# Distance attention of a decoder: scores of two heads in two row halves, query norms from three bf16 pieces, one query projection a pair of heads, row sums inverted on VectorE

## The chip, the cores and the metric

The kernel runs as one program on one core of a Trainium2 chip. The metric is the device time of one execution in microseconds (us), read as the median of several runs; lower is better. Engines are named as the profile names them: PE is TensorE (PEld its weight loads), DVE is VectorE, ACT is ScalarE, POOL is GpSimd, and SP issues most DMAs.

## What is computed

The reference is a decoder of two layers over x of 4 x 512 x 128 in fp32. The change touches only the first block, an attention by distance with 16 heads of 64:

```python
P = X @ W_in + b_in                      # 16 heads x (Q, K, V, G), 64 columns each
d2 = q2[..., :, None] + k2[..., None, :] - 2.0 * qk      # q2, k2: squared norms
W = jnp.power(EPS + jnp.sqrt(jnp.maximum(d2, 0.0)), -2)  # EPS = 1e-4
W = W / (EPS + jnp.sum(W, axis=-1, keepdims=True))
A = jnp.einsum('hbts,hbse->hbte', W, V)
H = G * A                                # then H @ W_out + b_out, added to x
```

Behind it come a cross attention, a mixture of experts with its own attention, a windowed attention, a second cross attention and a quantized feed-forward, all unchanged here.

## The kernel before

The distance attention is the first stage. It has 32 units (`UNITS`): four batches times eight pairs of heads (`PAIRS`). A unit u holds two heads, 512 queries and 512 keys in four key tiles of 128 (kt). Every engine runs a program written out by hand in its own order, and semaphores tie the engines together. What one iteration u of TensorE's loop holds, in this order:

- `scores(u)`: eight products S, one for each head and key tile, 128 x 512 fp32 each. The 128 contracted rows of one head are 64 rows of keys against -2(q + bias) and 64 rows of ones against (q + bias) squared, so one full-height product gives q2 - 2qk. For that `project_queries` projects each head's queries twice, into both halves of a 128-row result (QA and QB).
- `project_keys(u + 1)`: K and V of the next unit.
- `weighted_values(u - 1)`: PV, the weights of the unit before times its values (column halves for the two heads), and RS, the row sums of its weights (ones times the sums that GpSimd prepared).
- `project_queries(u + 1)` (QA, QB and the gates G), `key_norms(u + 1)` (k2) and `out_piece(u - 2)` (the output projection of gated values).

VectorE evacuates: `guard` takes each S, adds k2 and clamps it, eight times a unit, into D; `evacuate_keys`, `evacuate_queries` and `evacuate_gates` take the projections; `gated` multiplies PV by the gates that were divided by the row sums. ScalarE turns D into weights in place by `root` (Sqrt) and `weights` (Ln, Exp with scale -2), in two halves of 2048 elements, with two table loads a unit; it also squares the queries (`squares`) and inverts the row sums by Ln and Exp (`row_sums`). GpSimd adds the weights over key tiles (`sum_weights`) and multiplies the gates by the inverse (`scale_gates`). D has two buffers, unit parity choosing one.

PSUM has 8 banks. `psum_jobs` lists every result in TensorE's order, and `place_jobs` gives each the next bank of its pool in turn; a result waits until the result that had its bank was read. Before the change all results of a unit, PV and RS included, turn through pool "A" of seven banks.

## Time and profile before

| | us |
|---|---|
| median of three runs | 1385.69 |
| lowest, highest | 1381.74, 1387.22 |
| profiled execution, its own time | 1387.55 |
| its span, first to last instruction | 1385.7 |

The profile is of one execution. It gives busy time by engine, groups of instructions, the timeline, the waits, and the chain of work that ended last: from the last instruction back to what released it, step by step. Lines such as L1854 are lines of the kernel. L1854 is a score product S, L2216 a `guard`, L1863 PV, L1869 RS, L1843 k2, L1880 an output piece, L1896 a score product of the cross attention that falls into this stage once a batch, L2227 `gated`, L2352 and L2364 GpSimd's first sum and its gate product, L2028, L2036 and L2044 ScalarE's Sqrt, Ln and Exp. An fp32 product stands as two MATMUL records. The stage runs from 23.07 us to about 600 us.

### The profile page before, as it was taken

How to read it: one execution, taken by the hardware profiler on the slowest of the kernel's cores; microseconds unless marked ns; L12 is line 12 of the kernel's file. 1: busy time of each engine (PE TensorE's matmuls, PEld its weight loads, DVE VectorE, ACT ScalarE, POOL GpSimd, SP SyncE). 2: the span in 40 equal slices, each digit the busy share in tenths (PEclk: the TensorE clock that was granted, in tenths of full speed). 3: DMA queues.
4: the chain of work that ended last, by engine and by line, in shares of the span. 5: the costliest groups of instructions: out<-in, count | busy, mean ns of one | idle time of the engine just before them, and what ended most of it. 6: DMA issues, size and time to landing. Idle time of an engine off the chain costs nothing.

```text
span 1385.7 us, 17134 instructions
## 1 busy us (share of the span) xinstructions
PE 1263.2 (91%) x6134; PEld 697.4 (50%) x6134; DVE 987.1 (71%) x1816; ACT 929.9 (67%) x1200; POOL 507.5 (37%) x359
## 2 busy tenths in 40 slices
PE   6999999999999999988888888999899999977666
PEld 3455544444554445423222225777666776853444
DVE  7777777667777677657889882456468767758895
ACT  3999999999999998945677764455455445523321
POOL 2444444444444444754556430233200000025333
PEclk9999999999999999977999997999999999989777
DMA  8200000000000000100000000000100000000000
GB/s 178 61 1 1 0 0 1 0 0 1 1 1 0 0 1 1 62 1 16 1 0 1 2 0 1 0 1 1 57 1 1 1 0 1 1 1 1 0 8 23
DMA packets 27711, 15.01 MB, mean 11 GB/s; under 512 B 16638, under 2 KB 26476, under 8 KB 27500
## 3 DMA queue, kind: packets, MB, share of 16 engines
q1 hardware_dynamic: 27628, 13.92, 3.8%
q8 instruction: 50, 0.82, 0.2%
q14 instruction: 33, 0.27, 0.1%
HBM read 12.86 MB, written 1.05 MB: 10 GB/s over the span
## 4 chain that ended last, share of the span: by engine, by line
PE 78%; DVE 12%; issue 5%; POOL 2%; ACT 2%; DMA 0%; POOLq 0%; SPq 0%; ACTq 0%; DVEq 0%
PE PS L1854 16%; PE PS L1863 8%; DVE ARENA L977 5%; PE PS L850 4%; PE PS L1835 4%; PE PS L1169 4%; PE PS L833 4%; PE PS L754 3%; PE PS L1177 2%; PE PS L705 2%; PE PS L1200 2%; PE PS L721 2%; PE PS L1880 2%; PE PS L1192 2%; PE PS L1823 2%
## 5 line engine op out<-in xcount | busy, mean ns | idle before, releaser
L2216 DVE TENSOR_SCALAR ARENA<-PS,ARENA 128x512 f32<-128x512 f32 x256 | 189.9, 749 | 57.2 <-PE PS L1854 38.6
L1854 PE MATMUL PS<-ARENA 128*128 128x512 f32 x512 | 227.4, 597 | 3.1 <-issue 2.3
L2352 POOL TENSOR_TENSOR ARENA<-ARENA 128x1024 f32<-128x1024 f32 x64 | 151.0, 2360 | 126.6 <-ACT ARENA L2044 122.0
L977 DVE TENSOR_REDUCE ARENA<-PS 128x1 f32<-128x512 f32 x256 | 161.0, 681 | 32.5 <-PE PS L721 32.1
L895 ACT ACTIVATE ARENA<-PS 128x1024 f32<-128x1024 f32 x128 | 128.3, 1025 | 49.7 <-PE PS L740 49.6
L1854 PEld LDWEIGHTS PS<-ARENA 128*128 128x128 f32 x512 | 95.6, 191 | 115.1 <-issue 112.4
L2028 ACT ACTIVATE ARENA<-ARENA 128x2048 f32<-128x2048 f32 x64 | 122.2, 1911 | 33.6 <-DVE ARENA L2216 33.2
L2036 ACT ACTIVATE ARENA<-ARENA,consts_sb 128x2048 f32<-128x2048 f32 x64 | 127.7, 1996 | 0.4
L1863 PE MATMUL PS<-ARENA 128*64 128x512 f32 x512 | 118.4, 605 | 0.9 <-DVE ARENA L2216 0.9
L2044 ACT ACTIVATE ARENA<-ARENA 128x2048 f32<-128x2048 f32 x64 | 118.3, 1896 | 0.0
L2194 DVE TENSOR_SCALAR ARENA<-PS,BT 64x512 f32<-64x512 f32 x64 | 48.0, 749 | 79.2 <-PE PS L1835 75.6
L2364 POOL TENSOR_TENSOR ARENA<-ARENA 128x512 f32<-128x512 f32 x32 | 40.7, 1271 | 165.5 <-ACT ARENA L2055 165.4
L1128 POOL TENSOR_TENSOR ARENA<-ARENA 128x512 f32<-128x512 f32 x32 | 40.6, 1268 | 140.4 <-DVE ARENA L1086 140.2
L721 PE MATMUL PS<-ARENA 32*128 32x512 bf16 x256 | 73.2, 409 | 20.6 <-DVE ARENA L977 15.2
L2357 POOL TENSOR_TENSOR ARENA<-ARENA 128x512 f32<-128x512 f32 x64 | 81.4, 1272 | 5.0
L754 PE MATMUL PS<-ARENA 128*32 128x512 f32 x512 | 72.4, 638 | 11.4 <-issue 10.4
L1561 POOL TENSOR_TENSOR X<-X,W 128x512 f32<-128x512 f32 x4 | 5.1, 1267 | 205.4 <-DVE Y L2158 205.4
L928 ACT ACTIVATE ARENA<-PS,BN 128x512 f32<-128x512 f32 x64 | 43.1, 687 | 52.1 <-PE PS L833 52.1
L721 PEld LDWEIGHTS PS<-ARENA 32*128 32x128 bf16 x256 | 18.1, 92 | 102.1 <-DVE ARENA L977 65.6
L850 PEld LDWEIGHTS PS<-W,ARENA 128*128 128x128 f32 x512 | 61.7, 192 | 13.4 <-issue 12.9
L1863 PEld LDWEIGHTS PS<-ARENA 128*64 128x64 f32 x512 | 34.5, 138 | 61.3 <-issue 57.7
L1835 PE MATMUL PS<-XT,WQ 128*128 128x512 f32 x128 | 63.3, 617 | 0.0
(258 smaller groups left out, 2595.3 us busy)
## 6 DMA issues: line engine op xcount, KB each, us to landing
ARENA<-in_window_bias_dram SPq DMA_DIRECT2D x1, 1536.0 KB, 6.7
WKVG<-in_L_attn_W_in_dram SPq DMA_DIRECT2D x3, 448.0 KB, 6.9
X<-in_x_dram SPq DMA_DIRECT2D x4, 256.0 KB, 5.0
W<-in_L_ffn_w_dram SPq DMA_DIRECT2D x1, 1024.0 KB
out_dram<-X SPq DMA_DIRECT2D x4, 256.0 KB, 2.2
WQ<-in_L_attn_W_in_dram SPq DMA_DIRECT2D x2, 448.0 KB, 8.4
BV<-in_L_attn_b_in_dram SPq DMA_DIRECT2D x1, 512.0 KB, 6.5
Wout<-in_L_attn_W_out_dram SPq DMA_DIRECT2D x1, 512.0 KB, 4.7
```

Of the source, the lines that this page charges most:

```text
L721: done(pe.matmul(begin(("cS", n, j)), STK[r, w % 4, 0, t * P:(t + 1) * P], STK[r, w % 4, 1, :], start=True, stop=True), ("cS", n, j))
L850: mm = pe.matmul(o[:, t * P:(t + 1) * P], H1[:, i % 2, c, t * P:(t + 1) * P], W2[:, e, c, :], start=c == 0, stop=c == 1)
L895: act.activation(PT[m % PT_SLOTS], bank(("cP", m)), ACT.Exp, scale=0.5).then_inc(sem("c_exp"), 1)
L977: dve.tensor_reduce(NMX[:, w % 2, t, h:h + 1], bank(("cS", n, j)), AX.X, ALU.max, negate=True).then_inc(sem("c_max"), 1)
L1835: done(pe.matmul(o, w, XT[:, b], start=True, stop=True), (key, u))
L1854: done(pe.matmul(o, SK[:, hd, kt * P:(kt + 1) * P], MQ[:, hd, :], start=True, stop=True), ("S", u, c))
L1863: mm = pe.matmul(o[hd * 64:hd * 64 + 64, :], VA[:, u % 3, kt, hd * 64:hd * 64 + 64], D[:, u % 2, hd, kt, :], start=kt == 0, stop=kt == QT - 1)
L2028: act.activation(d, d, ACT.Sqrt).then_inc(sem("rooted"), 1)
L2036: act.activation(d, d, ACT.Ln, bias=const("eps_w")).then_inc(sem("logged"), 1)
L2044: act.activation(d, d, ACT.Exp, scale=-2.0).then_inc(sem("w_ready"), 1)
L2216: dve.tensor_scalar(D[:, u % 2, hd, kt, :], bank(("S", u, c)), K2[:, u % 2, kt, hd:hd + 1], 1e-30, ALU.add, ALU.max).then_inc(sem("guarded ...
L2352: pool.tensor_tensor(WPAIR, D[:, u % 2, hd, 0:2], D[:, u % 2, hd, 2:4], ALU.add).then_inc(sem("w_paired"), 1)
```

## The change

- One query projection a pair (Q) replaces QA and QB, with a single 128 x 512 product for both heads. Keys and queries of a pair now lie in one 128-row tile each, head 0 in rows 0 to 63 and head 1 in rows 64 to 127, with two buffers.
- Each score product contracts 64 rows, head 0 in the upper row half of the array and head 1 in the lower. The query norm comes into the same bank first, by a product of 32 rows in bf16: three rows hold the norm split into three bf16 pieces, PIECES has ones there and zeros in the other 29.
- The norms: VectorE squares the queries into QSQ, TensorE sums them over each head's rows (`query_norms`, q2), VectorE scales the result into QX, and GpSimd splits it in four instructions (`split_norms`).
- ScalarE loses `squares` and `row_sums`. VectorE inverts the row sums by one RECIPROCAL of 128 x 512 (`inverse`), between the fourth and fifth guard; EPS comes into RS by two small products.
- Keys and queries are projected two units ahead, V and G one unit ahead. RS of unit u - 2 now stands between the two halves of S(u), and `gated(u - 2)` behind the eighth guard of u. PV has a bank of its own (pool "PV"), pool "A" has six. The weights of u - 1 still enter PV in iteration u.
- D is ordered by key tile and then head; GpSimd sums it in three additions of 128 x 1024 where it had two of 1024 and two of 512 elements, and its gate product of u stands behind the sums and the split.

```diff
-POOLS = {"all": range(BANKS), "A": range(0, 7), "out0": range(7, 8), "cS": range(0, 3), "cV4": range(3, 4), "cP": range(4, 8)}
+POOLS = {"all": range(BANKS), "A": range(0, 6), "PV": range(6, 7), "out0": range(7, 8), "cS": range(0, 3), "cV4": range(3, 4), "cP": range(4, 8)}
...
+            def query_norms(u):
+
+                pe.wait_ge(sem("qsq"), u + 1)
+                o = begin(("q2", u))
+                done(pe.matmul(o, const("pairsum"), QSQ, start=True, stop=True), ("q2", u))
...
-            def scores(u):
-                pe.wait_ge(sem("mq_scaled"), 2 * u + 2)
-                pe.wait_ge(sem("mq_squared"), 2 * u + 2)
-                pe.wait_ge(sem("k_sb"), 2 * u + 2)
-                for c in range(8):
-                    hd, kt = divmod(c, QT)
-                    o = begin(("S", u, c))
-                    done(pe.matmul(o, SK[:, hd, kt * P:(kt + 1) * P], MQ[:, hd, :], start=True, stop=True),
+            def scores(u, half):
+
+                if half == 0:
+                    pe.wait_ge(sem("q_stack"), u + 1)
+                    pe.wait_ge(sem("mq_scaled"), u + 1)
+                    pe.wait_ge(sem("k_sb"), u + 1)
+                banks = {}
+                for c in range(4 * half, 4 * half + 4):
+                    g = slice(32 * (2 * (c % 2) + c // 2 % 2), 32 * (2 * (c % 2) + c // 2 % 2) + 32)
+                    banks[c] = begin(("S", u, c))
+                    pe.matmul(banks[c], PIECES[g, :], STKQ[g, u % 2, :], start=True, stop=False)
+                for c in range(4 * half, 4 * half + 4):
+                    kt, hd = divmod(c, 2)
+                    r = slice(64 * hd, 64 * hd + 64)
+                    done(pe.matmul(banks[c], SK[r, u % 2, kt * P:(kt + 1) * P], MQ[r, u % 2, :], start=False, stop=True),
                          ("S", u, c))
...
+            def row_sums(u):
+                pe.wait_ge(sem("w_summed"), u + 1)
                 o = begin(("RS", u))
                 for hd in range(2):
+                    pe.matmul(o[hd * 64:hd * 64 + 64, :], EPSW[0:32, :], PIECES[0:32, 0:1].to_broadcast([32, S]),
+                              start=True, stop=False)
+                for hd in range(2):
                     mm = pe.matmul(o[hd * 64:hd * 64 + 64, :], const("ones")[:, 0:64], WSUM[:, u % 2, hd, :],
-                                   start=True, stop=True)
+                                   start=False, stop=True)
                 done(mm, ("RS", u))
...
-                scores(u)
+                scores(u, 0)
+                if u >= 2:
+                    row_sums(u - 2)
+                scores(u, 1)
                 if u == 0:
-                    pe.wait_ge(sem("win_in"), 16 * 5)
+                    pe.wait_ge(sem("win_in"), 16 * 4)
+                    project_pair(1)
+                    query_norms(1)
+                    key_norms(1)
+                if u + 2 < UNITS:
+                    project_pair(u + 2)
                 if u + 1 < UNITS:
-                    project_keys(u + 1)
+                    project_values_and_gates(u + 1)
                 if u >= 1:
                     weighted_values(u - 1)
-                if u + 1 < UNITS:
-                    project_queries(u + 1)
-                    key_norms(u + 1)
+                if u + 2 < UNITS:
+                    query_norms(u + 2)
+                    key_norms(u + 2)
...
-            def row_sums(u):
-
-                full(act, ("RS", u))
-                if u >= 1:
-                    act.wait_ge(sem("rs_inv"), u)
-                act.activation(LR, bank(("RS", u)), ACT.Ln, bias=const("eps_w")).then_inc(sem("rs_log"), 1)
-                act.wait_ge(sem("rs_log"), u + 1)
-                if u >= 1:
-                    act.wait_ge(sem("gr"), u)
-                act.activation(RR, LR, ACT.Exp, scale=-1.0).then_inc(sem("rs_inv"), 1)
...
+            def evacuate_pair(u):
 
                 p = u % PAIRS
                 full(dve, ("K", u))
+                dve.tensor_scalar(SK[:, u % 2, :], bank(("K", u)), BKP[:, p:p + 1], None, ALU.add
+                                  ).then_inc(sem("k_sb"), 1)
+                full(dve, ("Q", u))
+                dve.tensor_scalar(MQ[:, u % 2, :], bank(("Q", u)), BQP[:, p:p + 1], -2.0, ALU.add, ALU.mult
+                                  ).then_inc(sem("mq_scaled"), 1)
+                dve.wait_ge(sem("k_sb"), u + 1)
+                dve.tensor_tensor(KSQ, SK[:, u % 2, :], SK[:, u % 2, :], ALU.mult).then_inc(sem("ksq"), 1)
+                dve.wait_ge(sem("mq_scaled"), u + 1)
+                dve.scalar_tensor_tensor(out=QSQ, in0=bank(("Q", u)), scalar=BQP[:, p:p + 1], in1=MQ[:, u % 2, :],
+                                         op0=ALU.add, op1=ALU.mult).then_inc(sem("qsq"), 1)
...
+                dve.tensor_scalar(QX, bank(("q2", u)), -0.5, None, ALU.mult).then_inc(sem("q2_sb"), 1)
...
+            def inverse(u):
+
+                full(dve, ("RS", u))
+                if u >= 1:
+                    dve.wait_ge(sem("gr"), u)
+                dve.reciprocal(RR, bank(("RS", u))).then_inc(sem("rs_inv"), 1)
...
                 for c in range(4):
-                    if c == 0 and u >= 2:
-                        full(dve, ("RS", u - 2))
                     guard(u, c)
+                if u >= 2:
+                    inverse(u - 2)
                 for c in range(4, 8):
                     guard(u, c)
+                if u >= 2:
+                    gated(u - 2)
+                if u == 0:
+                    evacuate_pair(1)
+                    query_norms(1)
+                    key_norms(1)
+                if u + 2 < UNITS:
+                    evacuate_pair(u + 2)
                 if u + 1 < UNITS:
-                    evacuate_keys(u + 1)
-                    evacuate_queries(u + 1)
-                if 1 <= u < UNITS - 1:
-                    gated(u - 1)
-                if u + 1 < UNITS:
+                    evacuate_values(u + 1)
                     evacuate_gates(u + 1)
-                    key_norms(u + 1)
+                if u + 2 < UNITS:
+                    query_norms(u + 2)
+                    key_norms(u + 2)
...
+                pool.tensor_tensor(WSUM[:, u % 2], D[:, u % 2, 0], D[:, u % 2, 1], ALU.add).then_inc(sem("w_paired"), 1)
...
+                pool.tensor_tensor(WPAIR, D[:, u % 2, 2], D[:, u % 2, 3], ALU.add).then_inc(sem("w_paired"), 1)
...
+                pool.tensor_tensor(WSUM[:, u % 2], WSUM[:, u % 2], WPAIR, ALU.add).then_inc(sem("w_summed"), 1)
+            def split_norms(u):
...
+                pool.tensor_scalar(HIQ, QX, const("piece_drops_high"), 0.0, ALU.mult, ALU.add).then_inc(sem("q_high"), 1)
...
+                pool.tensor_tensor(R1Q, QX, HIQ, ALU.subtract).then_inc(sem("q_rest"), 1)
...
+                pool.tensor_scalar(MIDQ, R1Q, const("piece_drops_mid"), 0.0, ALU.mult, ALU.add).then_inc(sem("q_mid"), 1)
...
+                pool.tensor_tensor(STKQ[:, u % 2], R1Q, MIDQ, ALU.subtract).then_inc(sem("q_stack"), 1)
...
-                if u >= 1:
-                    scale_gates(u - 1)
                 sum_weights(u)
+                if u + 3 < UNITS:
+                    split_norms(u + 3)
                 if u in (29, 30):
                     stack(pool, u - 29)
-            scale_gates(UNITS - 1)
+                scale_gates(u)
```

On TensorE, a whole stretch of one iteration of the first stage before the change, behind the scores: K, V, PV, RS, the two query projections, G and k2. The names in brackets are the semaphores that a row waits for.

```order
L1823 MATMUL PS<-XT,WKVG 128x512 [waits guarded]
L1826 MATMUL PS<-WKVG,XT 128x128 [waits guarded]
L1826 MATMUL PS<-WKVG,XT 128x128 x3
L1863 MATMUL PS<-ARENA 64x512 [waits guarded,v_sb,w_ready]
L1863 MATMUL PS<-ARENA 64x512 x7
L1869 MATMUL PS<-ARENA,consts_sb 64x512 [waits guarded,w_summed]
L1869 MATMUL PS<-ARENA,consts_sb 64x512
L1835 MATMUL PS<-XT,WQ 128x512 [waits guarded] x2
L1837 MATMUL PS<-XT,WKVG 128x512 [waits guarded]
L1843 MATMUL PS<-consts_sb,ARENA 128x128 [waits ksq,k_sb]
L1843 MATMUL PS<-consts_sb,ARENA 128x128 x3
```

The same stretch now, behind the scores. L1865 and L1868 are K and Q, L1874 V, L1878 G, L1918 PV, L1884 q2 and L1890 k2; two output rows follow, and then the next scores.

```order
L1865 MATMUL PS<-XT,WKVG 128x512 [waits guarded]
L1868 MATMUL PS<-XT,WQ 128x512 [waits rs_inv]
L1874 MATMUL PS<-WKVG,XT 128x128 [waits guarded]
L1874 MATMUL PS<-WKVG,XT 128x128 x3
L1878 MATMUL PS<-XT,WKVG 128x512 [waits guarded]
L1918 MATMUL PS<-ARENA 64x512 [waits w_ready,h_done,v_sb]
L1918 MATMUL PS<-ARENA 64x512 x3
L1918 MATMUL PS<-ARENA 64x512 [waits w_ready]
L1918 MATMUL PS<-ARENA 64x512 x3
L1884 MATMUL PS<-Y,consts_sb 128x512 [waits guarded,qsq]
L1890 MATMUL PS<-consts_sb,ARENA 128x128 [waits guarded,ksq]
L1890 MATMUL PS<-consts_sb,ARENA 128x128 x3
```

K, Q, V and G now stand ahead of PV. Q waits for `rs_inv`, the reciprocal; PV waits for `h_done`, which the `gated` of the unit before it raises, since the two have the one bank; RS has moved up between the scores.

On VectorE, before: the last guards of a unit, keys, values and queries, and then `gated` (L2227).

```order
L2216 TENSOR_SCALAR ARENA<-PS,ARENA 128x512 [waits bank_full0]
L2216 TENSOR_SCALAR ARENA<-PS,ARENA 128x512 [waits bank_full1]
L2176 TENSOR_SCALAR ARENA<-PS,BT 64x512 [waits bank_full2]
L2176 TENSOR_SCALAR ARENA<-PS,BT 64x512
L2182 TENSOR_TENSOR ARENA<-ARENA 64x512 [waits k_sb]
L2182 TENSOR_TENSOR ARENA<-ARENA 64x512
L2184 TENSOR_TENSOR ARENA<-PS,BV 128x512 [waits bank_full3]
L2194 TENSOR_SCALAR ARENA<-PS,BT 64x512 [waits bank_full6]
L2194 TENSOR_SCALAR ARENA<-PS,BT 64x512 [waits bank_full0]
L2227 TENSOR_TENSOR ARENA<-PS,ARENA 128x512 [waits gr,bank_full4]
```

Now: L2271 is a guard, L2247 the reciprocal, L2282 `gated`, L2218 and L2221 the keys and queries of two units ahead.

```order
L2271 TENSOR_SCALAR ARENA<-PS,ARENA 128x512 [waits w_paired,bank_full4,bank_full6,k2_sb]
L2271 TENSOR_SCALAR ARENA<-PS,ARENA 128x512 [waits bank_full5]
L2271 TENSOR_SCALAR ARENA<-PS,ARENA 128x512 [waits bank_full0]
L2271 TENSOR_SCALAR ARENA<-PS,ARENA 128x512 [waits bank_full1]
L2247 RECIPROCAL ARENA<-PS 128x512 [waits gr,bank_full2]
L2271 TENSOR_SCALAR ARENA<-PS,ARENA 128x512 [waits bank_full3]
L2271 TENSOR_SCALAR ARENA<-PS,ARENA 128x512 [waits bank_full4]
L2271 TENSOR_SCALAR ARENA<-PS,ARENA 128x512 [waits bank_full5]
L2271 TENSOR_SCALAR ARENA<-PS,ARENA 128x512 [waits bank_full0]
L2282 TENSOR_TENSOR ARENA<-PS,ARENA 128x512 [waits gr,bank_full6]
L2218 TENSOR_SCALAR ARENA<-PS,BKP 128x512 [waits bank_full1]
L2221 TENSOR_SCALAR ARENA<-PS,BQP 128x512 [waits bank_full2]
```

The reciprocal has come between the guards, and `gated` stands ahead of all projections.

On GpSimd, one iteration before (L2364 is the gate product):

```order
L2364 TENSOR_TENSOR ARENA<-ARENA 128x512 [waits h_done,g_sb,rs_inv]
L2352 TENSOR_TENSOR ARENA<-ARENA 128x1024 [waits w_summed,w_ready]
L2357 TENSOR_TENSOR ARENA<-ARENA 128x512 [waits bank_full5,w_paired]
L2352 TENSOR_TENSOR ARENA<-ARENA 128x1024 [waits w_summed,w_ready]
L2357 TENSOR_TENSOR ARENA<-ARENA 128x512 [waits bank_full5,w_paired]
L2364 TENSOR_TENSOR ARENA<-ARENA 128x512 [waits h_done,g_sb,rs_inv]
```

And now (three sums, four rows of the split, and L2448, the gate product, last):

```order
L2448 TENSOR_TENSOR ARENA<-ARENA 128x512 [waits h_done,g_sb,rs_inv]
L2418 TENSOR_TENSOR ARENA<-ARENA 128x1024 [waits bank_full5,w_ready]
L2422 TENSOR_TENSOR ARENA<-ARENA 128x1024 [waits w_summed,w_ready]
L2424 TENSOR_TENSOR ARENA<-ARENA 128x1024 [waits w_paired]
L2431 TENSOR_SCALAR WQ<-ARENA,consts_sb 128x512 [waits q_rest,q2_sb]
L2435 TENSOR_TENSOR WQ<-ARENA,WQ 128x512 [waits q_stack,q_high]
L2437 TENSOR_SCALAR WQ<-WQ,consts_sb 128x512 [waits q_rest]
L2441 TENSOR_TENSOR ARENA<-WQ 128x512 [waits bank_full0,q_mid]
L2448 TENSOR_TENSOR ARENA<-ARENA 128x512 [waits h_done,g_sb,rs_inv]
```

The gate product of a unit is now ahead of the sums of the next unit and waits for the reciprocal.

## Rows read from the trace of the kernel before

**Rows 1.** Busy time by engine over most of the first stage.

```profile
core 0: us, PE busy (x) PEld busy (x) DVE busy (x) ACT busy (x) POOL busy (x), PEclk, DMA share, GB/s
55.50:582.36 526.86, 526.86 (x2054) 260.94 (x2052) 383.70 (x598) 492.99 (x375) 256.12 (x153) 1.00 0.00 1
```

**Rows 2.** Chain that ended last, 300 to 340 us: start, length, piece.

```profile
305.68 6.87 PE PS L1854 x16
...
314.30 3.58 PE PS L1863 x16
317.88 0.86 PE PS L1869 x4
...
321.51 0.89 PE PS L1843 x8
322.41 0.89 PE PS L1880 x8
323.30 0.97 PE PS L1896 x2
324.27 7.06 PE PS L1854 x16
```

**Rows 3.** Timeline at one unit's first score product: start, length.

```profile
305.52 7.03 PE L1854 MATMUL PS<-ARENA 128*128 128x512 f32 x16
...
306.68 6.66 DVE L2216 TENSOR_SCALAR ARENA<-PS,ARENA 128x512 f32<-128x512 f32 x8 [1.30 <-PE PS L1854]
```

**Rows 4.** Groups by line and shape, whole span: busy us, mean ns, idle before.

```profile
L2216 DVE TENSOR_SCALAR ARENA<-PS,ARENA 128x512 f32<-128x512 f32 x256 | 189.9, 749 | 57.2 <-PE PS L1854 38.6
L2227 DVE TENSOR_TENSOR ARENA<-PS,ARENA 128x512 f32<-128x512 f32 x32 | 22.1, 691 | 5.2 <-POOL ARENA L2364 1.5
L2352 POOL TENSOR_TENSOR ARENA<-ARENA 128x1024 f32<-128x1024 f32 x64 | 151.0, 2360 | 126.6 <-ACT ARENA L2044 122.0
L2364 POOL TENSOR_TENSOR ARENA<-ARENA 128x512 f32<-128x512 f32 x32 | 40.7, 1271 | 165.5 <-ACT ARENA L2055 165.4
L1100 POOL TENSOR_SCALAR ARENA<-ARENA,consts_sb 128x512 bf16<-128x512 f32 x32 | 22.2, 705 | 84.1 <-ACT ARENA L877 84.1
L2028 ACT ACTIVATE ARENA<-ARENA 128x2048 f32<-128x2048 f32 x64 | 122.2, 1911 | 33.6 <-DVE ARENA L2216 33.2
L2036 ACT ACTIVATE ARENA<-ARENA,consts_sb 128x2048 f32<-128x2048 f32 x64 | 127.7, 1996 | 0.4
L2044 ACT ACTIVATE ARENA<-ARENA 128x2048 f32<-128x2048 f32 x64 | 118.3, 1896 | 0.0
L2028 ACT ACT_TABLE_LOAD x32 | 41.1, 1283 | 0.6
```

**Rows 5.** Groups of VectorE's RECIPROCAL, by shape.

```profile
L1001 DVE RECIPROCAL ARENA<-PS 128x16 f32<-128x16 f32 x16 | 4.1, 256 | 16.4 <-PE PS L763 15.6
...
L1609 DVE RECIPROCAL ARENA<-ARENA 128x44 f32<-128x44 f32 x8 | 3.4, 428 | 0.3
...
L1340 DVE RECIPROCAL ARENA<-ARENA 128x8 f32<-128x8 f32 x4 | 0.8, 195 | 0.2 <-ACT ARENA L1254 0.2
```

**Rows 6.** Timeline of TensorE in the second stage, products on 32 rows each.

```profile
714.14 0.39 PE L721 MATMUL PS<-ARENA 32*128 32x512 bf16 x1
714.15 0.39 PE L740 MATMUL PS<-ARENA 32*128 32x512 bf16 x2
714.15 0.38 PE L721 MATMUL PS<-ARENA 32*128 32x512 bf16 x1
```

**Rows 7.** Busy time by engine before and in the clock's first fall.

```profile
30.00:38.00 8.00, 5.66 (x26) 3.54 (x25) 6.67 (x11) 6.90 (x6) 5.42 (x5) 1.00 0.61 155
38.00:46.00 8.00, 8.00 (x16) 3.29 (x16) 4.76 (x7) 7.97 (x5) 4.34 (x3) 0.79 0.54 155
```

**Rows 8.** Timeline of TensorE: first scores of units 1, 2 and 31.

```profile
37.76 3.08 PE L1854 MATMUL PS<-ARENA 128*128 128x512 f32 x4 [2.35 <-issue]
...
56.26 2.31 PE L1854 MATMUL PS<-ARENA 128*128 128x512 f32 x5
...
582.36 7.03 PE L1854 MATMUL PS<-ARENA 128*128 128x512 f32 x16
```

More of the change, by code:

```diff
@@ L1733, in _ @@
                                  .partition_broadcast(P)).then_inc(sem("bv_in"), 16)
-                for half in range(2):
-                    sp.dma_start(WQ[:, heads, half, :], w_in[:, 0, heads]).then_inc(sem(name), 16)
+                sp.dma_start(WQ[:, 0, heads], w_in[:, 0, heads]).then_inc(sem(name), 16)
                 for kind in range(3):
@@ L1976, in tail @@
                     weighted_values(UNITS - 1)
+                    row_sums(UNITS - 1)
                 if n == TAIL["out2"]:
@@ L2057, in cross_queries_out @@
+                for half in range(2):
+                    act.wait_ge(sem("logged"), 2 * u + half + 1)
+                    act.activation(chunk(u, half), chunk(u, half), ACT.Exp, scale=-2.0).then_inc(sem("w_ready"), 1)
             def cross_queries_out(b):
@@ L2073, in _ @@
                 xt_out(0, b)
-            act.wait_ge(sem("bias_cols"), 1)
-            squares(0)
             for u in range(UNITS):
```

230 lines of the change are left out of this document (130 added, 100 removed).

## The prediction

> **What bounds the kernel now.** I read the busy times of the first stage first, then the chain that ended last, then single timelines. From 55.5 to 582.4 us TensorE is busy without a gap (526.86 of 526.86 us) at the full granted clock, 1.00, which is the 2.4 GHz level; ScalarE is busy for 493, VectorE for 384 and GpSimd for 256 [rows 1]. The chain in this stretch is TensorE alone. From one unit's scores at 305.68 to the next at 324.27 it takes 18.59 us, of which 0.97 is a cross-attention product that comes once a batch [rows 2]: a plain unit takes **17.62 us**. So TensorE's work is the limit, ScalarE comes next, VectorE has a quarter of its time free. Everything outside this stage keeps its code but for the hand-over into the second stage.
>
> **What the change takes from TensorE.** An fp32 product of 512 columns costs 0.86 us (16 records of scores in 6.87) [rows 2]. Eight scores fall from 6.87 to 3.44 if the two row halves run at once. For that the trace has only near relatives: products on different 32-row groups start within 0.01 us of each other, each 0.39 long [rows 6], and PV, whose heads use two column halves, does 16 records in 3.58 us, two for each 0.43 [rows 2]. The norm pieces add two groups of four such 32-row products, some 0.22 each; one of QA and QB goes (0.86) and q2 comes (0.86); the small EPS products add 0.2. Each change of the array's division seems to cost something: 3.58 for PV is 0.14 over eight times 0.43. A unit now has about nine changes in place of two, so 1 more. TensorE's own work is then 17.6 - 3.4 + 0.4 + 0.2 + 1.0 = **15.8 us a unit**. ScalarE keeps two each of Sqrt, Ln, Exp and table load: 2 x (1.911 + 1.996 + 1.896 + 1.283) = 14.2 us [rows 4]. If nothing else bound, the kernel would gain 1.8 us a unit.
>
> **What it adds to VectorE, and the ring that this closes.** The RECIPROCAL of 128 x 512 is not in the trace. The shapes that are: 8 elements 195 ns, 16 from PSUM 256, 44 at 428 [rows 5]. From 16 to 44 that is 6.14 ns an element, from 8 to 44 it is 6.47; carried on from 44 to 512 they give 3.30 and 3.46 us. I take **3.35 us**. The bound from below is the cost of any other 128 x 512 pass, 0.69 as for `gated` [rows 4], if the slope held only for short rows.
>
> The Trainium skill (VectorE: DVE Perf Modes, "Walkthrough", first fixed budget) says that the reciprocal is an iterative divide with a repeat count of 8; at the 0.96 GHz of its specifications that is an estimate of 8.33 ns an element and 4.3 us. By it the ring below would be 0.95 us longer and the time 1436. The rows give less than that, and the sum goes by the rows.
>
> The new order makes a ring of waits. PV(u-1) has to wait for `gated(u-2)`, since both PV results now use one bank; `gated(u-2)` is behind the eighth guard of u on VectorE; that is behind the reciprocal, which is behind guards 1 to 4; these need the scores of u; and the scores of u+1 stand on TensorE behind PV(u-1), q2, k2 and the output piece. Once round, from the start of S(u) to the start of S(u+1):
>
> - scores to first guard: 306.68 - 305.52 = 1.16 us [rows 3], plus 0.22 for the four norm pieces ahead, plus two changes of division at about 0.15: 1.7
> - guards 1 to 4, 4 x 0.749 [rows 4]: 3.0 (scores come faster, one each 0.43, so VectorE is never short; RS ends at about 3.5, before guard 4 at 4.7)
> - reciprocal: 3.35
> - guards 5 to 8: 3.0
> - `gated`: 0.69 [rows 4]; hand-over with the weight load, 0.1
> - PV 3.58; q2 0.86 and 0.2 for the change back; k2 0.89; output piece 0.89 [rows 2]
>
> Sum **18.25 us**. Bounds: changes of division free, 17.7; reciprocal at 3.46 and changes at 0.2, 18.6. So the ring, not TensorE's 15.8 us of work, sets the unit, and it is as long as the unit of before or a little longer. TensorE then stands idle twice a unit: ahead of Q, which waits for the reciprocal's bank, and ahead of PV.
>
> **What is hidden by the ring, and by how much.** VectorE: 8 x 0.749 guards, 3.35, and nine passes over 128 x 512 or nearly (K, Q, two squares, V, G, QX, `gated`) at 0.69 to 0.75, k2 0.15: about 15.2 us, so 3 us free; behind `gated` it has 2.9 us for K, Q and the squares, ready 0.7 before PV ends, so q2 does not wait. GpSimd: three sums 3 x 2.36, a split of two scalings (0.705) and two differences (1.27, as the gate product), 3.95, and the gate product: 12.3 us [rows 4]. The gate product waits for the reciprocal, at 8.1 of the ring, ends at 9.4, and `gated` asks for it at 11.1: cover 1.7. The sums of the next unit wait behind it and end at 16.5; the first guard of the next ring, at 18.25 + 1.7, needs the second of them, done at 14.1: cover 5.9. The split ends at 20.5 and is needed a ring later still. ScalarE: the second Sqrt can start at 11.1, the weights are ready at 11.1 + 1.9 + 1.3 + 4.0 + 3.8 = 22.1, 3.8 us into the next ring, and PV asks at 11.8: cover 8. The squares and the inverse taken from ScalarE therefore buy nothing.
>
> **Sum.** Before, S(2) starts at 56.26 and S(31) at 582.36 [rows 8]. Units 2 to 29 go round the ring: 28 x (18.25 - 17.62) = +17.6. Unit 30 has no q2 and k2: -1.5. Once a batch VectorE adds an output to x and takes statistics behind the last output piece, ahead of a guard that is now on the ring: about five times 1 us, +5. The start: the first scores come about 4 us later, for the split (3.95) is ahead of them; the two first iterations have neither reciprocal nor `gated` on their way and give about as much back: 0, give or take 5. The hand-over: the weights of unit 31 need a reciprocal more than before on VectorE, ScalarE follows 2 us later, and two reciprocals fall among VectorE's maxima of the second stage, half of them in its idle time: +3. In all +24 on this execution's 1387.55, so 1412; the median shown is 1.9 us lower, so **1410 us**.
>
> **Rivals.**
>
> - Faster, VectorE's reciprocal is cheap at 512 elements: at 0.7 the ring is 15.6 and TensorE's 15.8 us bind. 28 x (15.8 - 17.62) = -51 and the rest about +5: 1340. It decides at 2.7 us for the reciprocal, where the ring is 17.6. For it: nothing in the rows longer than 44 elements; against it: the even slope. Faster for any cause: 0.13.
> - No change: ring at its lower bound and the once-a-batch waits hidden, 28 x 0.1 and small change at both ends: 1380 to 1394, say 1388. Chance 0.15.
> - TensorE's clock falls. Between 30 and 38 us it was busy 5.66 of 8 us, 2.34 idle [rows 7] and all in one gap of 2.35 [rows 8]; in the next 8 us the granted clock was 0.79, part of it at the 1.2 GHz level. The new gaps are about 1.5 us ahead of Q and 1 us ahead of PV in each ring. If half of the units have 3.4 us of work on the ring at half clock, that is 28 x 0.85 = +24: 1434. Chance 0.15.
> - Row halves don't overlap: eight scores stay at 6.9 and TensorE's work is 19.2 us: 28 x 1.6 = +45 and the ends: 1437. Against it are the 32-row starts [rows 6]. Chance 0.06.
> - The reciprocal costs more on long rows than the short ones say: at 8 ns an element from 44 on it is 4.2 us and the ring 19.1, so 28 x 1.5 = +42 and the other terms +6: 1434. No row bends that way. Chance 0.04. The page named above would put it here.
> - The forecast, ring of 17.9 to 18.6: 0.47, with 1396 to 1422 as its own range.
>
> **Numbers.** The range 1376 to 1442 leaves out the cheap reciprocal and some long tail, 2 in 10. A measurement of this kernel tells about 0.5% (7 us) from no change. Faster 0.14, within 0.5% 0.16, slower 0.70.
>
> **What would show it.** In the profile of the changed kernel: RECIPROCAL of 128 x 512 at about 3350 ns; unit period 18.0 to 18.6 between batches; TensorE busy about 85% in the stage with waits for L2247 (ahead of Q) and L2282 (ahead of PV); score pairs at 0.43 a product; ScalarE below 80%; the chain passing through VectorE's guards and reciprocal, then PV. Wrong would be: a reciprocal under 2.7 us, a TensorE that is still full, PV waiting for anything other than `gated`, or a granted clock below 0.9 in the stage.

## The result and the profile after

The changed kernel took **1406.27 us** (median of four runs, 1397.52 to 1409.39) against 1384.95 for the kernel before in the same measurement: ratio 1.0145, 95% interval 1.0095 to 1.0196. That is slower, by more than the measurement's uncertainty. The profiled execution took 1405.35 us, with a span of 1403.4.

The same stretch of the first stage as in [rows 1], in a view of busy time by window (us, then busy time and count for each engine, then TensorE's granted clock):

```profile
60.00:560.00 500.00, 464.17 (x2213) 207.52 (x2210) 439.41 (x562) 392.07 (x243) 338.04 (x221) 1.00 0.00 1
```

TensorE, full before, is now idle for 7% of the stretch at a granted clock of 1.00. VectorE has risen to 88% and ScalarE has fallen to 78%. One unit, from the timeline (start, length, engine, line; at the end the idle time before it and what released it; this unit has no cross-attention score product of its own):

```profile
296.79 0.40 PE L1904 MATMUL PS<-ARENA,PIECES 32*128 32x512 bf16 x4
297.12 1.99 PE L1908 MATMUL PS<-ARENA 64*128 64x512 f32 x8
298.38 2.73 DVE L2271 TENSOR_SCALAR ARENA<-PS,ARENA 128x512 f32<-128x512 f32 x4 [3.07 <-PE PS L1908]
...
301.02 3.35 DVE L2247 RECIPROCAL ARENA<-PS 128x512 f32<-128x512 f32 x1
...
304.28 2.63 DVE L2271 TENSOR_SCALAR ARENA<-PS,ARENA 128x512 f32<-128x512 f32 x4
304.42 1.12 PE L1868 MATMUL PS<-XT,WQ 128*128 128x512 f32 x2 [0.56 <-DVE ARENA L2247]
...
306.83 0.68 DVE L2282 TENSOR_TENSOR ARENA<-PS,ARENA 128x512 f32<-128x512 f32 x1
...
307.61 3.65 PE L1918 MATMUL PS<-ARENA 128*64 128x512 f32 x16 [0.31 <-issue]
307.99 2.36 POOL L2422 TENSOR_TENSOR ARENA<-ARENA 128x1024 f32<-128x1024 f32 x1
...
308.74 2.15 DVE L2224 TENSOR_TENSOR ARENA<-ARENA 128x512 f32<-128x512 f32 x1
...
310.43 2.70 POOL L2424 TENSOR_TENSOR ARENA<-ARENA 128x1024 f32<-128x1024 f32 x1
310.82 0.74 DVE L2226 SCALAR_TENSOR_TENSOR Y<-PS,BQP,ARENA 128x512 f32<-128x512 f32 x1
...
311.61 1.12 PE L1884 MATMUL PS<-Y,consts_sb 128*128 128x512 f32 x2 [0.35 <-DVE Y L2226]
...
312.57 1.05 PE L1890 MATMUL PS<-consts_sb,ARENA 128*128 128x128 f32 x8
...
313.46 1.06 PE L1940 MATMUL PS<-Wout,ARENA 128*128 128x128 f32 x8
...
314.45 0.40 PE L1904 MATMUL PS<-ARENA,PIECES 32*128 32x512 bf16 x4
```

L1904 are the norm pieces, L1908 S, L2271 `guard`, L2247 the reciprocal, L1868 Q, L2282 `gated`, L1918 PV, L2224 and L2226 the squares of keys and queries, L1884 q2, L1890 k2, L1940 the output piece, L2422 and L2424 GpSimd's second and third sum. From pieces to pieces it is 314.45 - 296.79 = **17.66 us**, against 17.62 before [rows 2]. The links of the forecast ring follow each other in the forecast order:

| link | forecast | measured |
|---|---|---|
| pieces to first guard | 1.7 | 1.59 |
| guards 1 to 4 | 3.0 | 2.64 |
| reciprocal | 3.35 | 3.26 to the next start |
| guards 5 to 8 | 3.0 | 2.55 |
| `gated` and hand-over | 0.8 | 0.78 |
| PV to q2 | 3.58 | 4.00, 0.35 of it idle |
| q2, k2, output piece | 2.84 | 2.84 |
| sum | 18.25 | 17.66 |

TensorE's waits in the same 500 us show the three gaps (engine, line, released by: us, times, longest). Together they are 32.3 of its 35.8 us of idle time:

```profile
PE PS L1868 <- DVE ARENA L2247: 14.3, 27, 0.6
PE PS L1884 <- DVE Y L2226: 9.6, 27, 0.4
PE PS L1918 <- issue: 8.4, 27, 0.3
```

The ring closes in another way than forecast. `gated` ends at 307.51, and the keys, the queries and both squares keep VectorE busy until 311.56; q2 starts 0.05 us later. PV was done 0.35 us before q2 starts, so it is these four VectorE passes, and not PV, that lead from `gated` to q2.

The profile's chain that ended last doesn't show this path. From 300 to 340 us it consists of GpSimd's sums and split and of time it can't explain (47.8% "issue"). GpSimd isn't the limit: it is busy for 338 of the 500 us, and the next experiment shortens the unit without touching its work.

The loss is only in small part in the plain units. S(2) starts at 63.54 us against 56.26 and S(31) at 595.00 against 582.36 [rows 8]: +7.28 up to S(2), +5.36 in the 29 units from there, and the span's +17.70 leaves +5.06 behind S(31). That last part is a difference of two larger ones. The third stage's first product starts at 878.0 against 853.1, so the time from S(31) to there grew by 12.3 us; the stages behind it, with unchanged code, took 525.4 us against 532.6, 7.2 less.

### The profile page after: what moved, and what is told of

Same layout as the page of the kernel before. It is cut to its first block, busy times and chain, and to the rows that moved or that the text cites. A ratio compares the mean times of both kernels' runs of the same rounds, so it can differ in the third digit from the quotient of the medians.

```text
span 1403.4 us, 17798 instructions
## 1 busy us (share of the span) xinstructions
PE 1224.7 (87%) x6454; PEld 647.8 (46%) x6454; DVE 1077.6 (77%) x1820; ACT 844.8 (60%) x1072; POOL 628.3 (45%) x455
## 3 DMA queue, kind: packets, MB, share of 16 engines
HBM read 12.34 MB, written 1.05 MB: 10 GB/s over the span
## 4 chain that ended last, share of the span: by engine, by line
PE 36%; POOL 27%; issue 20%; DVE 14%; ACT 2%; DMA 0%; POOLq 0%; SPq 0%; ACTq 0%; DVEq 0%
POOL ARENA L2424 6%; POOL ARENA L2418 5%; DVE ARENA L1019 5%; POOL ARENA L2422 5%; PE PS L892 4%; PE PS L1211 4%; PE PS L875 4%; PE PS L796 3%; POOL WQ L2435 3%; POOL ARENA L2441 3%; PE PS L1219 2%; PE PS L1242 2%; PE PS L1234 2%; PE PS L747 2%; PE PS L1223 2%
## 5 line engine op out<-in xcount | busy, mean ns | idle before, releaser
L2271 DVE TENSOR_SCALAR ARENA<-PS,ARENA 128x512 f32<-128x512 f32 x256 | 171.5, 731 | 68.3 <-PE PS L1908 68.1
L1908 PE MATMUL PS<-ARENA 64*128 64x512 f32 x512 | 130.4, 629 | 0.0
L1918 PE MATMUL PS<-ARENA 128*64 128x512 f32 x512 | 118.2, 602 | 10.8 <-issue 10.8
L2100 ACT ACTIVATE ARENA<-ARENA,consts_sb 128x2048 f32<-128x2048 f32 x64 | 124.7, 1995 | 0.4
L2448 POOL TENSOR_TENSOR ARENA<-ARENA 128x512 f32<-128x512 f32 x32 | 40.6, 1270 | 171.2 <-DVE ARENA L2247 171.2
L2247 DVE RECIPROCAL ARENA<-PS 128x512 f32<-128x512 f32 x32 | 107.1, 3347 | 0.7 <-PE PS L1929 0.7
L1170 POOL TENSOR_TENSOR ARENA<-ARENA 128x512 f32<-128x512 f32 x32 | 40.6, 1270 | 133.6 <-DVE ARENA L1128 133.5
L2424 POOL TENSOR_TENSOR ARENA<-ARENA 128x1024 f32<-128x1024 f32 x32 | 85.5, 2670 | 2.5
L1918 PEld LDWEIGHTS PS<-ARENA 128*64 128x64 f32 x512 | 40.1, 138 | 86.4 <-issue 86.4
L2418 POOL TENSOR_TENSOR ARENA<-ARENA 128x1024 f32<-128x1024 f32 x32 | 75.6, 2363 | 0.0
L2422 POOL TENSOR_TENSOR ARENA<-ARENA 128x1024 f32<-128x1024 f32 x32 | 75.6, 2362 | 0.0
L1908 PEld LDWEIGHTS PS<-ARENA 64*128 64x128 f32 x512 | 44.9, 189 | 46.1 <-issue 46.1
```

The lines of the kernel that those rows point to most:

```text
L1908: done(pe.matmul(banks[c], SK[r, u % 2, kt * P:(kt + 1) * P], MQ[r, u % 2, :], start=False, stop=True), ("S", u, c))
L1918: mm = pe.matmul(o[hd * 64:hd * 64 + 64, :], VA[:, u % 3, kt, hd * 64:hd * 64 + 64], D[:, u % 2, kt, hd, :], start=kt == 0, stop=kt == QT - 1)
L2100: act.activation(chunk(u, half), chunk(u, half), ACT.Ln, bias=const("eps_w")).then_inc(sem("logged"), 1)
L2271: dve.tensor_scalar(D[:, u % 2, kt, hd, :], bank(("S", u, c)), K2[:, u % 2, kt, hd:hd + 1], 1e-30, ALU.add, ALU.max).then_inc(sem("guarded ...
L2418: pool.tensor_tensor(WSUM[:, u % 2], D[:, u % 2, 0], D[:, u % 2, 1], ALU.add).then_inc(sem("w_paired"), 1)
L2422: pool.tensor_tensor(WPAIR, D[:, u % 2, 2], D[:, u % 2, 3], ALU.add).then_inc(sem("w_paired"), 1)
```

## Experiments

Kernels are named by their label. Each was timed beside the kernel before on its own chip.

**The reciprocal on the ring: e1_copy_for_inverse.** A copy stands in the place of the reciprocal, so the weights are multiplied by their row sums and not divided.

```diff
-                dve.reciprocal(RR, bank(("RS", u))).then_inc(sem("rs_inv"), 1)
+                dve.tensor_copy(RR, bank(("RS", u))).then_inc(sem("rs_inv"), 1)
```

> The changed kernel with VectorE's RECIPROCAL of the row sums replaced by a plain copy of the same 128 x 512 tile in the same place (the inversion is left out, so the weights stay undivided). Theory of the ring: the copy costs about 0.7 us where the reciprocal holds VectorE 3.3 us, so the ring of 17.7 us shrinks by 2.6 us to 15.1, TensorE's own work of about 15.4 to 15.8 us takes over, and 28 units give 50 to 60 us: 1345 to 1355 us. Rival, TensorE or another engine bound the unit anyway and the reciprocal was hidden: within 10 us of the changed kernel's 1406.

Measured: 1353.22 us, ratio 0.9788 (0.9766 to 0.9811). Busy time in the stretch, and the copy among VectorE's groups (busy us, mean ns):

```profile
60.00:560.00 500.00, 494.69 (x2395) 221.46 (x2391) 386.04 (x603) 426.61 (x267) 372.12 (x243) 1.00 0.02 5
```
```profile
L2247 DVE COPY ARENA<-PS 128x512 f32<-128x512 f32 x30 | 20.4, 681 | 0.1
```

TensorE is 99% busy, and a plain unit takes 16.0 us. So 16.0 is TensorE's own work (15.8 in the prediction), and the 2.67 us by which the copy is shorter gave back 1.63 us a unit (17.67 to 16.04), until TensorE bound. The reciprocal is on the ring that sets the unit.

**The inverse on ScalarE: e2_inverse_on_scalar.** The rest of the change is kept; the row sums are inverted by Ln and Exp at the end of ScalarE's iteration, where it has time, except for the last two units.

```diff
+            def row_sums(u):
+                full(act, ("RS", u))
+                if u >= 1:
+                    act.wait_ge(sem("gr"), u)
+                act.activation(RR, bank(("RS", u)), ACT.Ln).then_inc(sem("rs_log"), 1)
+                act.wait_ge(sem("rs_log"), u + 1)
+                act.activation(RR, RR, ACT.Exp, scale=-1.0).then_inc(sem("rs_inv"), 1)
...
+                if 1 <= u < UNITS - 1:
+                    row_sums(u - 1)
...
-                if u >= 2:
-                    inverse(u - 2)
```

> The changed kernel with the row sums of units 0 to 29 inverted on ScalarE by Ln and Exp behind the unit's weights, as the kernel before did it, in place of the reciprocal on VectorE. Theory of the ring: VectorE's share of the ring falls by 3.3 us; ScalarE has 14.2 us of work a unit and takes 1.3 more, 15.5, about as much as TensorE's 15.4 to 15.8; a unit of 15.8 to 16.3 us gives 40 to 52 us: 1354 to 1366 us. Rival, ScalarE's in-order wait for the row sums ahead of the next Sqrt closes a ring of its own (scores, row sums, Ln and Exp, table, two Sqrt, table, Ln, Exp, which is at least 3.5 + 1.3 + 14.2 = 19 us): units of 17 to 19 us and no gain, 1400 to 1440 us.

Measured: **1360.61 us**, ratio 0.9845 (0.9833 to 0.9858), below both kernels. The timeline of one inverse, and busy time in the stretch:

```profile
311.05 0.60 ACT L2110 ACTIVATE ARENA<-PS 128x512 f32<-128x512 f32 x1 [1.45 <-PE PS L1929]
311.68 0.63 ACT L2112 ACTIVATE ARENA<-ARENA 128x512 f32<-128x512 f32 x1
```
```profile
60.00:560.00 500.00, 493.51 (x2390) 221.24 (x2388) 367.83 (x574) 460.51 (x328) 373.01 (x242) 1.00 0.02 5
```

The inversion costs ScalarE 1.23 us where VectorE needs 3.35, beside 92% busy ScalarE and 99% busy TensorE. Plain units take 16.0 us. Of the whole change, the move of the inverse to VectorE is the part that loses.

**The row halves: e4_full_rows.** Each score product contracts all 128 rows, so that both heads are added together in it; nothing else differs.

```diff
-                    r = slice(64 * hd, 64 * hd + 64)
+                    r = slice(0, 128)
```

> The changed kernel with each score product contracting all 128 rows of the pair's tiles in place of one head's 64 (so the products of the two heads are added together and every score holds both), which gives the array no second row half to work on at once. Theory: eight products cost 6.9 us of TensorE again in place of 3.4; the ring sees only the slower pace of the first four (0.86 in place of 0.66 each, and the row sums behind them 1.7 us later, so the reciprocal starts about 1.2 us later) while TensorE's own work becomes 19 us and binds: 28 x 1.4 to 1.7 = 40 to 48 us more, 1446 to 1454 us. Rival, the row halves did not overlap in the changed kernel: no change, 1403 to 1409 us.

Measured: 1448.92 us, ratio 1.0481 (1.0466 to 1.0496); a plain unit takes 19.15 us. TensorE is busy for all of the stretch:

```profile
60.00:560.00 500.00, 500.00 (x2050) 227.74 (x2049) 416.44 (x516) 366.29 (x226) 314.27 (x205) 1.00 0.00 1
```
```profile
304.53 3.70 PE L1908 MATMUL PS<-ARENA 128*128 128x512 f32 x8
```

Four products take 3.70 us in full height, and 1.99 in row halves. TensorE's work is 19.15 a unit against 16.04, so the halves save 3.1 us (3.4 forecast).

**The change's reciprocal alone: e5_before_with_reciprocal.** The kernel before, with the inverse moved from ScalarE to VectorE behind the values, ahead of the queries' evacuation.

```diff
+                if u >= 1:
+                    inverse(u - 1)
                 if u + 1 < UNITS:
...
-                    if hd == 0 and u >= 1:
-                        row_sums(u - 1)
```

> The kernel before with one part of the change alone: the row sums inverted by VectorE's RECIPROCAL, placed between the value and the query evacuations, where VectorE waited 2.6 us for the query projections; ScalarE's Ln and Exp of the row sums are gone. Theory, the reciprocal's place and not its length decides: VectorE has 12.8 us of work a unit there and takes 3.35, 16.1 of 17.6, and the queries come 0.4 to 0.8 us late for the next scores: 31 x 0.4 to 0.8 us more than 1383, 1395 to 1408 us. Rival, 3.35 us on VectorE cost nearly their length anywhere in this stage: 31 x 2.6 = 80 us, 1463 us.

Measured: 1414.52 us, ratio 1.0221 (1.0169 to 1.0272), 6.5 above the upper end of what the theory gave. The timeline says why it isn't free there (L1869 RS, L2212 the reciprocal, L2191 the queries' evacuation, L1854 S):

```profile
311.26 1.98 PE L1835 MATMUL PS<-XT,WQ 128*128 128x512 f32 x4
311.38 3.36 DVE L2212 RECIPROCAL ARENA<-PS 128x512 f32<-128x512 f32 x1 [1.65 <-PE PS L1869]
...
314.65 1.43 DVE L2191 TENSOR_SCALAR ARENA<-PS,BT 64x512 f32<-64x512 f32 x2
...
316.14 1.12 PE L1854 MATMUL PS<-ARENA 128*128 128x512 f32 x2 [0.26 <-DVE ARENA L2191]
```

The queries lie evacuated at 316.08, and S starts 0.06 us later. Plain units take 18.0 to 18.1 us, and S(31) starts at 606.1 instead of 582.36. The mechanism is of the same kind, a long VectorE pass ahead of something that TensorE asks for. What the reciprocal costs in the units with once-a-batch work (19.0 to 21.6 us here) I sized too small.

**The squares beside GpSimd: e3_ksq_from_psum.** The one wait in the ring that the prediction lacks is q2's for the squares. The cause seen in the trace is L2224: 680 ns at the shortest, 2159 in the median.

```profile
L2224 DVE TENSOR_TENSOR ARENA<-ARENA x32: 680/2159/2170, 20.0 to 565.3; 128x512 f32<-128x512 f32 x32
```

It multiplies two operands that lie in SBUF. Here it is made from the bank of K, as the squares of the queries are:

```diff
-                dve.tensor_tensor(KSQ, SK[:, u % 2, :], SK[:, u % 2, :], ALU.mult).then_inc(sem("ksq"), 1)
+                dve.scalar_tensor_tensor(out=KSQ, in0=bank(("K", u)), scalar=BKP[:, p:p + 1], in1=SK[:, u % 2, :],
+                                         op0=ALU.add, op1=ALU.mult).then_inc(sem("ksq"), 1)
```

> The changed kernel with the squares of the keys formed from PSUM (key projection plus bias, times the keys in SBUF) in place of the product of two SBUF operands, which takes 2.16 us beside GpSimd's addition and 0.68 us without it. Theory, the SBUF product of two operands waits for GpSimd: it takes 0.74 us, the squares of the queries are ready 1.4 us earlier, TensorE's wait of 0.36 us ahead of q2 is gone, and the unit falls from 17.69 to 17.3: 29 x 0.36 = 10 us, 1393 to 1399 us. Rival, VectorE is slow there because of GpSimd whatever it reads: no change, 1403 to 1409 us.

Measured: 1399.28 us (1386.0 to 1406.73), ratio 1.0111 (1.007 to 1.0151). Its groups and its timeline:

```profile
L2224 DVE SCALAR_TENSOR_TENSOR ARENA<-PS,BKP,ARENA 128x512 f32<-128x512 f32 x28 | 20.8, 742 | 0.0
```
```profile
302.92 2.36 POOL L2423 TENSOR_TENSOR ARENA<-ARENA 128x1024 f32<-128x1024 f32 x1
...
303.68 0.74 DVE L2224 SCALAR_TENSOR_TENSOR ARENA<-PS,BKP,ARENA 128x512 f32<-128x512 f32 x1
...
306.13 1.12 PE L1884 MATMUL PS<-Y,consts_sb 128*128 128x512 f32 x2
```

The pass is short with GpSimd's sum beside it, q2 no longer waits but follows PV, as the prediction had it, and a plain unit takes 17.25 us, 0.37 less than before the change. The median stood at the end of a wide spread, so I timed this kernel and the changed one again, together and on one chip.

> The changed kernel itself, unaltered, as the measure for the next run on the same chip: 1.011 to 1.018 times the kernel before, with executions up to 0.5% apart from one another.

> Once more the changed kernel with the key squares formed from PSUM, beside the changed kernel on the same chip. Theory, the SBUF product of two operands waited for GpSimd and held q2 back by 0.36 us a unit: 8 to 13 us (0.6 to 0.9%) below the changed kernel. Rival, the 7 us between the first two measurements were the spread of chips and executions: the same within 3 us.

Measured: 1403.56 us for the changed kernel (ratio 1.0166, 1.0119 to 1.0213) and 1389.2 for this one (ratio 1.0073, 1.0041 to 1.0105): 14 us apart by the medians and 13 by the ratios, at the upper end of the 8 to 13 expected or just above it. Of the 18.3 us between the two profiled executions, 11.0 lie between S(2) and S(31), as 0.4 us in each of 29 units would give; 6.7 lie behind S(31), where between 650 and 680 us TensorE's granted clock was 0.69 in the one and 1.00 in the other. With the edit the change is still slower than before, though its plain units are shorter: the start and the hand-over keep their cost.

**Both cures: e2b_scalar_and_ksq.** The inverse on ScalarE, and the squares from the bank of K.

> The inverse on ScalarE as before (exponential of minus the logarithm), and the keys' squares besides made from the bank of K rather than from two operands in SBUF, which frees VectorE of 1.4 us a unit. Theory (with the inverse on ScalarE TensorE's own work of 16.0 us sets the unit, and VectorE has time to spare): no change against the kernel with the inverse on ScalarE alone, 1356 to 1364. Rival (q2 still waits 0.3 us a unit for the squares there): 1350 to 1355.

Measured: 1359.99 us, ratio 0.9822 (0.9783 to 0.986), no different from the 1360.61 of the inverse on ScalarE alone. VectorE has 25 us less to do in the stretch (342.56 us busy against 367.83) and TensorE, at 492.81, doesn't notice it. One edit is worth 13 to 14 us on the ring and nothing off it.

**The price of the pieces: e7_no_pieces.** As e2, but the norm pieces aren't added, so the query norms are missing from the distances.

```diff
-                    pe.matmul(banks[c], PIECES[g, :], STKQ[g, u % 2, :], start=True, stop=False)
```

> The inverse on ScalarE, and the eight products a unit that add the query norms by three bf16 pieces left out of TensorE (the pieces are still split and written; the query norms are then missing from the distances). With TensorE the limit their price shows in the time: two groups of four products that overlap, 0.40 us each, and two changes of the division of rows. Theory of the prediction (0.22 a group and about 0.15 a change): 2 x 0.22 + 0.3 = 0.7 us a unit, 22 us in all, 1336 to 1342. If a group costs its whole 0.40 and each change 0.2: 1.2 us a unit, 1320 to 1328. If they cost nothing beside the scores: 1360.

Measured: 1344.03 us, ratio 0.9722 (0.969 to 0.9753), 16 us under e2b on the same chip and 2 above the range that I gave: a plain unit takes 15.48 us in place of 16.04. The pieces cost 0.56 us a plain unit, less than the 0.7 that I gave them.

**The reciprocal in VectorE's gap: e6_reciprocal_in_gap.** VectorE idles ahead of the first guard. There the reciprocal should cost nothing, so RS of u - 1 goes behind k2 on TensorE and the reciprocal to the end of VectorE's iteration.

```diff
-                if u >= 2:
-                    inverse(u - 2)
...
+                if 1 <= u < UNITS - 1:
+                    inverse(u - 1)
                 if after_batch(u, 0) is not None:
```

> The changed kernel with the same instructions in another order: the row sums of unit u - 1 stand behind k2 in iteration u on TensorE (before, those of u - 2 between the scores), and the reciprocal stands at the end of VectorE's iteration, where VectorE waited 2.2 us for the next scores. Theory of the ring: from the first guard to the gated product VectorE needs 3.3 us less, the ring is 14.4 us, and what binds is TensorE's 16.0 us (measured with the inverse on ScalarE) or VectorE's own sequence, about 16.2: 1355 to 1368 us. Rival, the reciprocal now delays the next unit's first guard by its length less the gap and a new ring (k2, row sums, reciprocal, guards, gated, PV) is as long as the old one: 1395 to 1410 us.

Measured: 1454.07 us, ratio 1.0517 (1.0489 to 1.0544). Both expectations were wrong. Plain units take 16.9 to 17.5 us, but seven units 22.6 to 29.0. One of these, from the timeline (L2203 is the normalization of y that falls behind a batch, L2448 the gate product, L2418 to L2424 the sums):

```profile
249.52 3.36 DVE L2247 RECIPROCAL ARENA<-PS 128x512 f32<-128x512 f32 x1 [1.18 <-PE PS L1929]
...
252.80 6.10 DVE L2203 TENSOR_SCALAR Y<-X,MV,RSTD 128x128 f32<-128x128 f32 x4
252.96 1.26 POOL L2448 TENSOR_TENSOR ARENA<-ARENA 128x512 f32<-128x512 f32 x1 [0.92 <-DVE ARENA L2247]
254.18 2.34 POOL L2418 TENSOR_TENSOR ARENA<-ARENA 128x1024 f32<-128x1024 f32 x1
256.47 2.34 POOL L2422 TENSOR_TENSOR ARENA<-ARENA 128x1024 f32<-128x1024 f32 x1
...
258.82 2.71 DVE L2271 TENSOR_SCALAR ARENA<-PS,ARENA 128x512 f32<-128x512 f32 x4
...
259.61 1.26 PE L1904 MATMUL PS<-ARENA,PIECES 32*128 32x512 bf16 x2 [6.29 <-DVE ARENA L2271]
```

Four passes that take 0.25 us each at the shortest last 6.10 together. The first starts ahead of GpSimd's gate product. The other three end 0.08 to 0.09 us behind the gate product, the first addition and the second: one pass comes through between two GpSimd instructions. The guards stand behind them, TensorE idles for 6.29 us, and its granted clock over this unit and over another of the kind is 0.87 and 0.81:

```profile
250.80:276.40 25.60, 19.25 (x86) 8.37 (x82) 20.44 (x23) 14.68 (x10) 12.23 (x9) 0.87 0.00 0
406.00:433.00 27.00, 20.14 (x83) 8.38 (x82) 21.42 (x32) 14.50 (x11) 11.38 (x9) 0.81 0.00 1
```

**The once-a-batch work first: e10_extras_first.** The same kernel, with VectorE's once-a-batch work ahead of the reciprocal instead of behind it.

> The inverse in VectorE's gap again (a reciprocal of the unit before, behind the key and query norms, its row sums behind k2 on TensorE), and VectorE's once-a-batch work (addition to x, statistics, normalization of y, cross attention) now ahead of that reciprocal in its iteration instead of behind it. In the first kernel with the inverse in the gap the plain units went round in 16.9 to 17.5 us, but seven units took 22.7 to 29.0 us; in them four normalizing passes, 128x128 each from SBUF to SBUF, took 6.10 us beside GpSimd's three additions, and TensorE's granted clock was 0.81 to 0.87 over the unit. Theory (those passes fell behind the reciprocal into the time of GpSimd's additions, and the gap of 6.3 us that they left took TensorE's clock down): ahead of the reciprocal they lie beside the split of the weights or beside nothing, the long units go, and the time falls by seven times 8 to 10 us to 1375 to 1400. Rival (the units are long because of where the reciprocal itself stands, or because of its bank): still above 1430.

Measured: 1422.29 us, ratio 1.0283 (1.0238 to 1.0329). The normalization was a cause: between 200 and 540 us its median fell from 1858 to 470 ns, the time fell by 32 us, and the unit of 28.6 us now takes 22.5. It was not the whole cause, for 1375 to 1400 was expected and six units of 22 to 25 us remain. In one of them, whose pieces start at 211.28 (L2286 is the addition to x, L2193 the statistics, L1865 K):

```profile
211.46 0.69 DVE L2286 TENSOR_TENSOR X<-X,PS 128x512 f32<-128x512 f32 x1 [2.33 <-PE PS L1940]
212.18 0.87 DVE L2193 BATCH_NORM_STATS2 STAT<-X 128x6 f32<-128x128 f32 x4
...
213.38 3.33 DVE L2247 RECIPROCAL ARENA<-PS 128x512 f32<-128x512 f32 x1
...
216.77 0.39 PE L1904 MATMUL PS<-ARENA,PIECES 32*128 32x512 bf16 x1 [2.85 <-DVE ARENA L2247]
...
218.52 3.79 PE L1908 MATMUL PS<-ARENA 64*128 64x512 f32 x8
...
222.24 2.02 PE L1865 MATMUL PS<-XT,WKVG 128*128 128x512 f32 x2
```

Now the once-a-batch work holds the reciprocal back: it starts 2.1 us behind the pieces, and TensorE's second group of scores waits 2.85 us for it. Behind this wait the second four scores take 3.79 us and K 2.02, against 1.99 and 1.13 in the changed kernel; the granted clock between 218.5 and 226 us is 0.63. The units that start at 400.92 and 515.90 us show the same order, with waits of 3.21 and 2.78 us and scores of 3.68 and 3.79. How the 5 to 8 us that such a unit has over a plain one divide between wait and clock, no run separates. The plain units have another reason for not reaching 16.0 us. One starts here:

```profile
233.79 3.36 DVE L2247 RECIPROCAL ARENA<-PS 128x512 f32<-128x512 f32 x1 [1.18 <-PE PS L1929]
...
235.09 1.99 PE L1908 MATMUL PS<-ARENA 64*128 64x512 f32 x8
...
237.06 2.63 DVE L2271 TENSOR_SCALAR ARENA<-PS,ARENA 128x512 f32<-128x512 f32 x4
```

TensorE starts S 1.3 us behind the reciprocal's start, so the first guard waits out the rest of it: 1.97 us from S to guard, where the changed kernel has 1.26. The "gap" is not one: RS, from which the reciprocal starts, stands too close ahead of the next scores.

## Why the prediction was right, and where it wasn't

- **What bounds.** Right but for the last stretch. A ring of waits through guards, reciprocal and `gated` sets the unit, not TensorE's work: shortening the reciprocal by 2.67 us took 1.63 us off the unit, until TensorE's own 16.0 us bound. From `gated` to q2 it runs over VectorE's keys, queries and squares and not over PV. The sign that I named for this, a chain through VectorE's guards and the reciprocal, the profile did not give.
- **TensorE's own work** at 15.8 us: 16.0. The halves saved 3.1 us instead of 3.4, and the pieces cost 0.56 instead of 0.7. That they overlap is shown by e4, and the rival with 19.2 us a unit is what one gets without them: 1449, where the rival gave 1437.
- **The reciprocal**: 3347 ns in the mean over the changed kernel's stretch, by the slope of the short rows [rows 5]. The Trainium skill's repeat count of 8 (VectorE: DVE Perf Modes, "Walkthrough"), from which I had worked out an estimate of 4.3 us, would have made the unit dearer; the measured 3.35 us decides.
- **The guards.** Mis-sized. I multiplied the mean duration of 0.749 us [rows 4] by eight, but the record of one overlaps the next: four last 2.73 us, a pitch of about 0.66. That made the ring 0.81 us too long, and the unit 17.66 instead of 18.25. The term of 28 units, +17.6, should have been 28 x 0.05 = +1.4. Units 2 to 29 together took 4.0 us more than before, so the rest of the once-a-batch waits is about 2.6 and not 5. The unit of 17.66 also lies outside the 18.0 to 18.6 that I had named as a sign.
- **The squares.** "Ready 0.7 before PV ends so q2 does not wait" failed. The keys' squares lasted 2.15 us instead of 0.69, and q2 waited 0.35. The trace of the kernel before held a hint: its squares of the keys (L2182, also from SBUF) take 690 ns in the median but up to 2631. In the list of VectorE's passes I wrote nine and named eight; the sum of 15.2 us is that of eight.
- **The gap ahead of PV** is 0.31 us and not 1, and the one ahead of Q 0.56 and not 1.5, since the ring is shorter than I had it and TensorE's work a little longer. TensorE is busy for 93% and not 85%.
- **Start.** I gave 0, give or take 5. It was +7.3 at S(2): the first scores come 5.0 us later (28.09 against 23.07; about 4 forecast), unit 0 takes 6.3 us more, since two pairs' projections and norms stand one behind the other in it, and unit 1, which has no row sums and no reciprocal yet, gives back 4.0. A part of the loss is TensorE's clock. Behind 4.00 us of idle time it was granted 0.50 between 27 and 32 us, and 0.72 between 37 and 43:

```profile
27.42 0.74 PE L1904 MATMUL PS<-ARENA,PIECES 32*128 32x512 bf16 x4 [4.00 <-issue]
28.09 3.79 PE L1908 MATMUL PS<-ARENA 64*128 64x512 f32 x8
...
38.84 1.89 PE L1884 MATMUL PS<-Y,consts_sb 128*128 128x512 f32 x2 [2.62 <-DVE Y L2226]
```
```profile
27.00:32.00 5.00, 4.58 (x16) 1.53 (x16) 1.50 (x3) 0.00 (x0) 5.00 (x5) 0.50 0.42 80
```

  Later the same four scores take 1.99 us and q2 1.12. With k2 (1.92 against 1.05) these stretches come to 3.4 us more than at the full clock, an estimate from these rows; the fall in the kernel before [rows 7] made the scores of unit 1 8.80 us long instead of 7.03.
- **Unit 30** at -1.5: +1.3. The scores of unit 31 wait 2.61 us for ScalarE, a wait that the forecast doesn't have.
- **Hand-over** at +3: +12.3 from S(31) to the third stage. It is worse than the +5.1 over the rest of the span shows, because the unchanged stages behind it were 7.2 us shorter than before. I have no cause for that; in the other kernels they take 525.2 to 529.6 us. Between 650 and 680 us the granted clock was 0.71, against 0.95 before. With the squares from PSUM (e9) it was 1.00 there, and S(31) to the third stage took 276.4 us, where the changed kernel took 283.0 and the kernel before 270.7.
- **Sum.** 7.3 + 5.4 + 5.1 is the 17.7 of the span, where I had 0 + 21.1 + 3 = 24. The total came near by luck: the ring's term, too large by 16, stood in for a start and a hand-over that were too small, and 7.2 us came back where nothing was changed. The mechanism was right in the main; its size was not.
- **The clock.** Granted 1.00 from 60 to 560 us: gaps of 0.3 to 0.6 us didn't take it down there. It fell behind gaps of 2.35 us [rows 7, rows 8], 4.00 in the start above, 6.29 in e6 and 2.85 in e10. So this rival was wrong for the ring and right for the start, where I had not put it.
- **No change.** The plain unit is in fact 0.05 us longer and no more, as the "no change" rival had it; the loss came from the start, the batches and the end.
